# One exponential over two key blocks, four output buffers, one register load a unit, and prefix sums in a transformer block with routed experts

## The diff under test

- The exponential over the third and fourth key block of a pair is one instruction of 768 columns; it waits for the scores of both blocks.
- The second stage has four output buffers instead of two; GpSimd scatters the first two tiles of a unit once VectorE's first addition is done, not both.
- TensorE reads the four expert numbers of a unit ahead of the unit, not one ahead of each tile.
- The ranks of the positions are made of prefix sums on VectorE and three products, instead of fourteen products; the second half of the FFN's bias is folded in later in the first iteration.
- The output projection does its products with high parts for both halves of a bank before those with low parts. The first units of the second stage are normalized in another order, and two loads of the start are waited for later.

```diff
         def exps(b, p):
-                for kc in range(NT):
-                    until(act, sT_ready, b, NT * p + kc + 1)
+                for kc, n in ((0, 4 * P), (1, 4 * P), (2, 6 * P)):
+                    banks = 2 if kc == 2 else 1
+                    until(act, sT_ready, b, NT * p + kc + banks)
                     if kc % 2 == 0 and p >= 4 and p % 2 == 0:
                         until(act, ctx_half, b, p - 4 + kc // 2 + 1)
-                    n = 4 * P if kc < NT - 1 else 2 * P
-                    nc.scalar.activation(probs[:, p % 4, 4 * P * kc:4 * P * kc + n], score_bank[kc][:, 0:n],
-                                         ACT.Exp, scale=SCALE).then_inc(exp_done, 1)
+                    nc.scalar.activation(probs[:, p % 4, 4 * P * kc:4 * P * kc + n],
+                                         score_banks[:, 512 * kc:512 * kc + n],
+                                         ACT.Exp, scale=SCALE).then_inc(exp_done, banks)
...
-                pool.wait_ge(p2_out, 2 * n + (P2_LEAD + 2))
-                apart(pool, "Pool")
                 for j in range(RUN):
+                    if j % 2 == 0:
+                        pool.wait_ge(p2_out, 2 * n + (P2_LEAD + 1 + j // 2))
+                        apart(pool, "Pool")
                     nc.gpsimd.indirect_dma_start(
-                        out, bass.IndirectOffsetOnAxis(ap=scatter_rows[:, i % 2, j:j + 1].bitcast(U32), axis=0),
-                        rows_out[i % 2][:, j, :], None,
-                        bounds_check=NB * L - 1, oob_is_err=False).then_inc(p2_scatter[i % 2], 16)
+                        out, bass.IndirectOffsetOnAxis(ap=scatter_rows[:, i % NOUT, j:j + 1].bitcast(U32), axis=0),
+                        rows_out[i % NOUT][:, j, :], None,
+                        bounds_check=NB * L - 1, oob_is_err=False).then_inc(p2_scatter[i % NOUT], 16)
...
             unit_sqrt(0, 0)
+            unit_norm(0, 0)
             unit_sqrt(1, 1)
-            unit_norm(0, 0)
-            unit_sqrt(2, 2)
             unit_norm(1, 1)
             unit_copy(0, 0)
+            unit_sqrt(2, 2)
...
-                nc.vector.tensor_tensor(r_onehot, r_cand, spread(r_small[:, 1, :]), ALU.is_equal).then_inc(route_dve, 1)
+                link(nc.vector.tensor_tensor(r_onehot, r_cand, spread(r_small[:, 1, :]), ALU.is_equal))
+                nc.vector.memset(r_cand[:, 0, :], 0.0)
+                link(nc.vector.tensor_copy(r_cand[:, 1, :], r_onehot[:, 0, :]))
+                link(nc.vector.tensor_tensor(r_cand[:, 2, :], r_cand[:, 1, :], r_onehot[:, 1, :], ALU.add))
+                link(nc.vector.tensor_tensor(r_cand[:, 3, :], r_cand[:, 2, :], r_onehot[:, 2, :], ALU.add))
+                nc.vector.tensor_tensor(r_groups, r_cand[:, 3, :], r_onehot[:, 3, :], ALU.add).then_inc(route_dve, 1)
+                dve.wait_ge(route_dve, 1)
...
             def unit_out(n, i, n0):
-                if not (isinstance(n, int) and n < 2):
-
-                    dve.wait_ge(p2_scatter[i % 2], n0 * (16 * RUN // 2) + 16 * RUN * (i // 2))
+                if not (isinstance(n, int) and n < NOUT):
+
+                    dve.wait_ge(p2_scatter[i % NOUT], n0 * (16 * RUN // NOUT) + 16 * RUN * (i // NOUT))
...
             def route_ranks():
                 pe.wait_ge(route_dve, 1)
-                for c in range(NT):
-                    for c2 in range(c + 1):
-                        mm(ffn_bank[0][:, NE * c:NE * c + NE], const("before") if c2 == c else const("ones"),
-                           r_onehot[:, c2, :], start=c2 == 0, stop=c2 == c)
-                for c in range(NT):
-                    last = mm(ffn_bank[0][:, NE * NT:NE * NT + NE], const("ones"), r_onehot[:, c, :], start=c == 0,
-                              stop=c == NT - 1)
-                last.then_inc(route_mm, 1)
+                ranks = ffn_bank[0][:, 0:NE * NT]
+                mm(ranks, const("before"), r_onehot.rearrange("p c e -> p (c e)"), start=True, stop=False)
+                mm(ranks, const("ones"), r_cand.rearrange("p c e -> p (c e)"), start=False, stop=True)
+                mm(ffn_bank[0][:, NE * NT:NE * NT + NE], const("ones"), r_groups, start=True, stop=True).then_inc(route_mm, 1)
...
                     if b is not None and m == MAX_AT:
                         max_transposes(b, 0)
-                    if c is None and m == 1:
-                        hidden_bias(1)
...
                     scores_T(b, 0, (2, 3))
                     max_transposes(b, 1)
+                    if c is None:
+                        hidden_bias(1)
...
             def project_out(c, u):
                 until(pe, cTh_done, c, KD)
-                for s in range(2):
-                    cols = slice(P * (2 * u + s), P * (2 * u + s) + P)
-                    last = split_product(score_bank[2 + u][:, D * s:D * s + D], [
-                        (cn_h[:, k, cols], cn_l[:, k, cols], wo_h[:, k, :], wo_l[:, k, :]) for k in range(KD)],
-                        rows=True, low=lambda: until(pe, cTl_done, c, KD))
+                for low in range(2):
+                    if low and u == 0:
+                        until(pe, cTl_done, c, KD)
+                    for r in range(2):
+                        rows = slice(P * (2 * u + r), P * (2 * u + r) + P)
+                        terms = [(cn_l[:, k, rows], wo_h[:, k, :]) for k in range(KD)] if low else \
+                            [(cn_h[:, k, rows], w[:, k, :]) for w in (wo_h, wo_l) for k in range(KD)]
+                        for i, (lhsT, rhs) in enumerate(terms):
+                            last = mm(score_bank[2 + u][:, D * r:D * r + D], lhsT, rhs,
+                                      start=not low and i == 0 and r == 0, stop=bool(low) and i == KD - 1 and r == 1,
+                                      skip_group_check=True)
...
             def unit_products(n, i):
+                _, experts = nc.values_load_multi_w_load_instructions(
+                    unit_expert[0:1, bass.ds(n * RUN, RUN)], engines=[mybir.EngineType.PE], min_val=0, max_val=NE - 1)
                 pe.wait_ge(p2_copied, n * KD + KD)
                 pe.wait_ge(p2_out, 2 * n + (P2_LEAD - 2))
                 nT = p2_T[i % 2]
                 for j in range(RUN):
-                    e = pe.value_load(unit_expert[0:1, bass.ds(n * RUN + j, 1)], min_val=0, max_val=NE - 1)
+                    e = experts[j]
```

More of the change, by code:

```diff
@@ L55 @@
 DEPTH = 8
+NOUT = 4
 NUNIT = -(-(-(-(L + NE * (SLOTS - 1)) // SLOTS)) // RUN)
@@ L109, in sem @@
             return ctx.enter_context(nc.semaphore(name))
-        score_bank = [ctx.enter_context(nc.psum_tensor(f"score_bank{i}", [P, 512], F32)) for i in range(4)]
+        score_banks = ctx.enter_context(nc.psum_tensor("score_banks", [P, 4 * 512], F32))
+        score_bank = [score_banks[:, 512 * i:512 * i + 512] for i in range(4)]
         ffn_bank = [ctx.enter_context(nc.psum_tensor(f"ffn_bank{i}", [P, 512], F32)) for i in range(2)]
@@ L171, in build @@
         row_index = sb("row_index", [P, (NUNIT + 5) * RUN], I32)
-        scatter_rows = sb("scatter_rows", [P, 2, RUN], I32)
+        scatter_rows = sb("scatter_rows", [P, NOUT, RUN], I32)
         y_rows = sb("y_rows", [P, NT], I32)
@@ L201, in build @@
         b1_mm = sem("b1_mm")
+        b1_done = sem("b1_done")
         route_mm = sem("route_mm")
@@ L313, in build @@
         P2_LEAD = 4
-        p2_scatter = [sem(f"p2_scatter{i}") for i in range(2)]
+        p2_scatter = [sem(f"p2_scatter{i}") for i in range(NOUT)]
         HL = NE * KD * D
@@ L341, in build @@
         assert len(rows_in) == DEPTH
-        rows_out = [x_b2, x2]
+        rows_out = [x_b2, x2] + [staged[:, HL + unit_cols * i:HL + unit_cols * (i + 1)].rearrange("p (j d) -> p j d", j=RUN)
+                                 for i in range(2)]
+        assert 2 * unit_cols == NE * D
         unit_normed = [normed, x1]
@@ L364, in col @@
             return v.rearrange("(m p) -> p m", p=P)
-        NFIRST, NLOAD = 12, 8
+        NFIRST, NLOAD = 10, 10
         x_rows = x.rearrange("b (t p) d -> b p t d", p=P)
@@ L384, in _ @@
                     .then_inc(first_loaded, 16)
-            for i, v in enumerate((ln1_w, ln1_b, ln2_w, ln2_b)):
+            for i, v in enumerate((ln1_w, ln1_b)):
                 sp.dma_start(ln_col[:, i, :], col(v, KD), allow_slow_non_contiguous=True).then_inc(first_loaded, 16)
@@ L389, in _ @@
             sp.dma_start(cst, consts).then_inc(loaded, 16)
+            for i, v in enumerate((ln2_w, ln2_b)):
+                sp.dma_start(ln_col[:, 2 + i, :], col(v, KD), allow_slow_non_contiguous=True).then_inc(loaded, 16)
             sp.dma_start(wo_raw, Wo.rearrange("(k p) n -> p k n", p=P)).then_inc(loaded, 16)
@@ L675, in _ @@
                 scatter(NUNIT - TAIL + i, i)
-            for i in range(2):
-                pool.wait_ge(p2_scatter[i], 16 * RUN * (NUNIT // 2))
+            for i in range(NOUT):
+                pool.wait_ge(p2_scatter[i], 16 * RUN * len(range(i, NUNIT, NOUT)))
         @block.scalar
```

(28 more changed lines are left out.)

## The computation

```python
x = x + attn_block(layernorm(x))        # 16 heads of 16, causal, window of 128 keys, then an FFN of 1024 with gelu
x = x + routed_ffn(layernorm(x))

# routed_ffn: the expert (one of 8) of a row depends on the row's position alone
scores = pe @ sign(tile_sigs).T          # 512 x 8
idx = argmax(scores, axis=-1)            # one expert for each of the 512 positions
y = x @ W[idx].T + b[idx]                # 256 x 256 weights of the chosen expert
```

## Where the time went without the edit

| | before |
|---|---|
| median of three runs | 2343.55 us (2343.43 to 2343.89) |
| profiled execution's own time | 2342.44 us |
| its span in the trace | 2340.7 us |
| TensorE matmuls busy | 2265.2 us (97%) |
| TensorE weight loads busy | 1829.7 us (78%) |
| VectorE busy | 1676.0 us (72%) |
| ScalarE busy | 1203.1 us (51%) |
| GpSimd busy | 1418.7 us (61%) |
| TensorE's share of the chain that ended last | 83% |
| granted TensorE clock, mean | 0.983 |

### Its profile

One profiled execution on the slowest core, in us unless ns is written; L12 is line 12 of the kernel. 1 busy time (PEld: TensorE's weight loads), 2 busy tenths in 40 slices (PEclk: granted clock), 3 DMA queues, 4 the chain that ended last, 5 costly groups with the idle time before them and its releaser, 6 DMA issues.

```text
span 2340.7 us, 54857 instructions
## 1 busy us (share of the span) xinstructions
PE 2265.2 (97%) x15488; PEld 1829.7 (78%) x15489; DVE 1676.0 (72%) x4896; ACT 1203.1 (51%) x2204; POOL 1418.7 (61%) x2357
## 2 busy tenths in 40 slices
PE   7799999999999999999999999999999999997997
PEld 6577788887888878788887788878788887776775
DVE  5877777777777777777777777777777777744664
ACT  2455554545555555554545555555554545544654
POOL 3456665556665566665556665566665556652766
PEclk7899999999999999999999999999999999998999
DMA  6334455445444444455455534444455445433552
GB/s 171 56 79 98 93 106 109 103 106 109 106 88 96 95 95 95 93 107 109 103 106 109 106 88 96 95 95 95 93 106 109 103 106 109 97 70 129 191 186 96
DMA packets 153805, 246.03 MB, mean 105 GB/s; under 512 B 36258, under 2 KB 96034, under 8 KB 153762
## 3 DMA queue, kind: packets, MB, share of 16 engines
q1 hardware_dynamic: 141092, 211.96, 42.8%
q0 software_dynamic: 12672, 33.58, 4.1%
HBM read 58.76 MB, written 52.43 MB: 48 GB/s over the span
## 4 chain that ended last, share of the span: by engine, by line
PE 83%; DVE 5%; issue 5%; ACT 3%; POOL 2%; DMA 1%; SPq 1%; DVEq 0%; POOLq 0%; ACTq 0%
PE ffn_bank L1329 23%; PE ffn_bank L1481 17%; PE score_bank L1432 9%; PE score_bank L1498 8%; PE mix_bank L1517 8%; PE mix_bank L1329 4%; PE score_bank L1329 3%; PE score_bank L1362 2%; PE ffn_bank L1689 2%; ACT probs L736 1%; PE mix_bank L1441 1%; PE score_bank L1689 1%; DVE cn_l L991 1%; PE mix_bank L1388 1%; DVE nT_l L991 1%
## 5 line engine op out<-in xcount | busy, mean ns | idle before, releaser
L736 ACT ACTIVATE probs<-score_bank 128x512 f32<-128x512 f32 (+1 forms) x1024 | 480.1, 555 | 183.0 <-PE score_bank L1498 182.9
L612 POOL TENSOR_SCALAR_AFFINE_SELECT probs<-probs 128x256 f32<-128x256 f32 x1280 | 567.3, 485 | 10.3 <-ACT probs L736 10.1
L1481 PE MATMUL ffn_bank<-w,hidden 128*128 128x256 f32 x2048 | 501.3, 381 | 0.0
L1481 PEld LDWEIGHTS ffn_bank<-w,hidden 128*128 128x128 f32 x2048 | 365.4, 190 | 39.9
L1088 DVE TENSOR_REDUCE row_max<-score_bank 128x2 f32<-128x256 f32 x1024 | 381.9, 414 | 0.0
L1081 DVE COPY_PREDICATED score_bank<-wraps_half,score_bank 128x128 f32<-128x128 uint32 x1024 | 250.3, 290 | 141.8 <-PE score_bank L1432 135.7
L721 ACT ACTIVATE hidden<-ffn_bank,b_col 128x512 f32<-128x512 f32 x256 | 176.2, 688 | 324.5 <-PE ffn_bank L1329 324.5
L1025 DVE COPY_PREDICATED probs<-wraps,v_ones 128x256 f32<-128x256 uint32 x512 | 284.0, 619 | 80.0 <-ACT probs L736 79.6
L1432 PE MATMUL score_bank<-k_stack,q_pad 96*128 96x192 f32 (+2 forms) x2048 | 322.7, 288 | 13.7 <-DVE row_max L1088 10.4
L1432 PEld LDWEIGHTS score_bank<-k_stack,q_pad 96*128 96x128 f32 x2048 | 297.5, 196 | 45.0 <-DVE row_max L1088 8.5
L1498 PE MATMUL score_bank<-q_pad,k_stack 98*128 98x512 f32 (+1 forms) x1024 | 317.8, 411 | 0.7 <-ACT probs L736 0.5
(11 more groups left out here) (200 smaller groups left out, 4010.2 us busy)
## 6 DMA issues: line engine op xcount, KB each, us to landing
q_pad<-q_h SPq DMA_DIRECT2D x512, 128.0 KB, 2.4
k_stack<-k_h SPq DMA_DIRECT2D x512, 64.0 KB, 2.0
q_pad<-q_l SPq DMA_DIRECT2D x256, 128.0 KB, 2.4
attended<-shape_constants SPq DMA_DIRECT2D x32, 544.0 KB, 10.1
x_in<-in_L_attn_x SPq DMA_DIRECT2D x32, 512.0 KB
k_stack<-k_l SPq DMA_DIRECT2D x256, 64.0 KB, 2.0
hidden<-attended SPq DMA_DIRECT2D x18, 512.0 KB, 4.0
ctxT<-attended SPq DMA_DIRECT2D x8, 512.0 KB, 4.1
```

Of the source, the lines that this page charges most:

```text
L612: done = nc.gpsimd.affine_select(out=block[:, s], in_=block[:, s], compare_op=ALU.is_ge, fill=0.0, base=0 if sign == 1 else WINDOW - P, pa ...
L736: nc.scalar.activation(probs[:, p % 4, 4 * P * kc:4 * P * kc + n], score_bank[kc][:, 0:n], ACT.Exp, scale=SCALE).then_inc(exp_done, 1)
L1481: last = mm(bank[:, D * (t % 2):D * (t % 2) + D], hidden[:, m, P * t:P * t + P], w2[:, m, :], start=m == 0, stop=m == NM - 1)
```

## Expected

TensorE, its matmuls busy for 97% of the span, was taken to bound the kernel. The terms 12 + 2 + 2 + 6 + 2 = 24 us less gave 2320 us, range 2305 to 2334.

## Timing with the edit

New time over old: 1.0033, so close to no change.

The kernel became slower. The changed kernel takes 2351.94 us (median of 6 runs, 2350.31 to 2354.2), the kernel before 2344.07 us beside it (2343.43 to 2345.2): a ratio of 1.0033, 95% interval 1.0023 to 1.0044, 7.9 us more. The profiled execution took 2351.56 us.

A forecast was written before the change was run, and what follows sets the result against it.

The forecast's parts named there:

- the steady part: Steady iterations: same work on TensorE; merged exponential and the projection's new order counted as 2 us less in all.
- TensorE's weight loads wait only 46.9 us for exponentials: Steady iterations: these waits total 46.9 us in 256 pairs, 0.18 us each, while ScalarE already waits 183 us for scores.
- the third bank comes free later, the fourth earlier: Score banks under the merged exponential: opposite shifts in release, counted within the 2 us less in all.
- the other outcome: Merged exponential holds the third bank longer: 0.15 us in each of 256 pairs, 38 us, about 2360 us; slower: 0.06.
- 12 us less: Second stage: four buffers and early register load take most of the waits away; scatters on GpSimd, 174 us, limit next.
- the 15.1 us that TensorE's transposes waited for normalized rows: Second stage: VectorE's scatter waits make ScalarE normalize late, so transposes wait 15.1 us; most of it would go.
- VectorE's 27.6 us of waiting for scatters: Second stage: VectorE waits 27.6 us for scatters to leave one of two output buffers, delaying statistics of coming units.
- the single reads: Second stage: expert registers leave 16.0 us of idle weight loading, much of it hidden; early load takes most away.
- The first iteration: Rank products fall from 5.8 us to about 1, VectorE's sums add about 1, bias products find slack: 6 us less.
- The stage's earlier start: Second stage starts earlier: 2 us gained.
- The earlier last scatters: Last scatters of the second stage leave earlier: 2 us gained.
- The projection's order: Output projection in the steady iterations: its new order was counted within the 2 us less in all.

## Afterwards

### Why the prediction was wrong

**The main cause.** The forecast was 2320 us; the kernel took 2351.94 us, 7.9 us more than the kernel before beside it (2344.07). The cause is the merged exponential: one instruction over the third and fourth block frees the third PSUM bank later than two instructions did, and TensorE's scores of the next pair wait for that bank. With two exponentials put back and the rest of the change kept, the kernel took 2336.3 us, 0.28% less than the kernel before (2342.9 us in that comparison); with the merged exponential alone added to the kernel before it took 2354.6 us, 0.46% more. The steady iteration, from its first gelu to the next one's, took 63.87 us with two exponentials and 64.3 to 64.4 us with the merged one, both times. Over 31 iterations the traces of the changed kernel and of the one before differ by 15.6 us; the first iteration and the edges of the second stage gained about 10.5 us, and the units of the second stage lost 3.7.

**The step that failed.** The forecast put the steady part, the iterations with the merged exponential and the projection's new order, at "2 us less", on the ground that TensorE's weight loads wait only 46.9 us for exponentials and that "the third bank comes free later, the fourth earlier". The first half took the waits that were there as a bound on what could change; they rose by 22 us. The second half named the mechanism and set its two sides against each other. They do not cancel. The third bank came free later at both places that lost time, by 0.22 us ahead of pair 2 (pairs count from 0) and by 0.53 us ahead of pair 7; the fourth came free only 0.06 us earlier at the one and 0.26 us later at the other (0.14 us of both figures at pair 7 is the time already lost at pair 2). And TensorE fills the banks in order, so a later third bank holds up the fourth block too. The forecast named the other outcome with this very mechanism, a third bank held longer, at 0.15 us in each of 256 pairs, 38 us, and gave "slower" a chance of 0.06. Measured, the cost is 0.46 us an iteration, about 0.06 us a pair on average, and falls on two pairs of eight only, those whose four blocks TensorE sends in one go while the exponentials of the pair before still run: 0.17 us at pair 2, 0.34 us at pair 7. In the other pairs the bank is free by the time TensorE comes to it; in four of them other work stands between the scores.

**What the merge was to save.** In the costliest groups of the profile's page ScalarE's exponentials fell from 480.1 to 461.5 us busy, 18.6 us or 0.07 us a pair. Even that is mostly overlap: where ScalarE runs a pair's exponentials back to back, from the start of one pair's to the next pair's takes 1.71 us before and 1.69 us after. And ScalarE was busy for 51% of the span and waited 183 us for scores, so time spared there had little to give the kernel. The Trainium skill, on the page "Perfetto Trace Analysis", section "Optimizing Scalar/DVE Operations", has the rule the other way round: "If Scalar/Vector aren't saturated, but are causing bubbles on other engines, breaking up instructions may allow work to be completed sooner." This trace agrees: splitting the instruction gave the 0.46 us an iteration back.

**Late release and late start.** With two exponentials that both wait for the fourth block's scores, the iteration took 63.97 us, where it took 64.33 with the merged one and 63.87 with two that do not wait. So 0.36 of the 0.46 us come from the bank held until the end of the longer instruction, and 0.10 from the later start.

**The second stage.** Forecast: 12 us less by four buffers and the early register read. Measured: a unit (four tiles of 128 rows) went from 5.56 to 5.67 us, 3.7 us more over 32 units. Three things were wrong in that step.

First, the 15.1 us that TensorE's transposes waited for normalized rows were read as a loss spread over the units. The list of waits (us in total, times, longest) shows one wait of 14.8 us, at the stage's start. Before:

```profile
PE mix_bank L1336 <- ACT normed L806: 15.1, 2, 14.8
```

After:

```profile
PE mix_bank L1351 <- ACT normed L815: 10.6, 1, 10.6
```

Second, VectorE's 27.6 us of waiting for scatters were not on the path. Before, VectorE waited 28.4 + 23.0 us for products beside 14.6 + 13.0 for scatters, 79.0 us in all; with four buffers, but one register read ahead of each tile as before, it waited 21.9 + 19.0 + 18.3 + 16.9 = 76.1 us for products alone. The wait got another name, and a unit took 5.55 us, as before. There was little for buffers to give: from 2160 to 2310 us TensorE's matmuls were busy for 148.2 of 150 us before and for 146.9 with four buffers and single reads, against 136.3 with four reads at once. (The ends of matmuls are modelled, so this is a sign and no proof.)

Third, the single reads were counted as a cost that one load would remove. Four numbers read in one load make the unit slower: with single reads put back, all else kept, it fell from 5.67 to 5.55 us and the span by 4.1 us, and all three kernels timed with four reads have units of 5.67 to 5.68 us, all three with single reads 5.53 to 5.56. The records of TensorE's sequencer for the line of the read say why (min/median/max ns). Before:

```profile
L1685 PEldq FUSED_REGOPS  x264: 46/151/165, 2141.5 to 2327.3; - x132
L1685 PEldq TENSOR_LOAD <-unit_expert x136: 297/306/737, 2141.6 to 2327.0; - x136
```

After:

```profile
L1703 PEldq FUSED_REGOPS  x168: 46/146/165, 2147.2 to 2331.9; - x168
L1703 PEldq SEQ_ASSERT  x136: 18/18/32, 2148.1 to 2332.1; - x136
L1703 PEldq TENSOR_LOAD <-unit_expert x34: 328/337/571, 2147.3 to 2330.4; - x34
```

The loads became a quarter as many, but each number still has its register operation of 0.15 us and its assertion, and in the unit shown below these pairs start 0.28 us apart, 1.1 us for four. Now all four stand ahead of the unit's first product, with only the transposes before them to hide behind. Where the transposes came late, the weight loads stood idle for 1.11 us. After:

```profile
2255.75 0.86 PEld L1351 LDWEIGHTS mix_bank<-ident,normed 128*128 128x128 f32 x8 [0.26 <-ACT normed L815]
2257.72 0.19 PEld L1712 LDWEIGHTS score_banks<-k_stack,all_ones 128*128 128x128 f32 x1 [1.11 <-issue]
```

In the kernel before, at such a place:

```profile
2247.99 0.85 PEld L1336 LDWEIGHTS mix_bank<-ident,normed 128*128 128x128 f32 x8 [0.73 <-ACT normed L806]
2249.09 0.19 PEld L1687 LDWEIGHTS score_bank<-k_stack,all_ones 128*128 128x128 f32 x1 [0.25 <-issue]
```

That the unit is slowed by the four reads is shown by putting single reads back; that the loop over VectorE's statistics and ScalarE's normalization brings the transposes late is argued from the timeline. With the statistics of three of a unit's four tiles left out, the unit took 5.49 us with four reads at once and 5.45 us with single reads, less of a gain with four reads than the 0.5 us that loop had promised, and the reads still stood open. So what brings the transposes late, and what sets a unit of 5.55 us, stays open.

**What was right.** The first iteration: 6 us forecast, 5.1 measured, by 1.2 us of products in place of 5.8, by the bias products moved into slack and by the two loads waited for later (these were not run apart). The stage's earlier start: 2 us forecast, 3.2 + 1.5 measured, of which no run takes the 3.2 apart. The earlier last scatters: 2 forecast, 0.7 measured.

**The projection's order** was forecast to do next to nothing, and did. TensorE runs through it 0.36 us faster: from 1066.90 us to the next work at 1070.22 before, from 1069.92 to 1072.88 after. It loses this again at the transposes of the second layer norm, and with two exponentials put back and the new order kept the iteration took 63.87 us, as before. TensorE's timeline before:

```profile
1066.90 0.51 PE L1329 MATMUL score_bank<-wo_h,cn_h 128*128 128x256 f32 x2
...
1070.22 2.75 PE L1481 MATMUL ffn_bank<-w,hidden 128*128 128x256 f32 x12
...
1075.43 1.27 PE L1441 MATMUL mix_bank<-ident,normed 128*128 128x128 f32 x8
```

After:

```profile
1069.92 0.51 PE L1432 MATMUL score_banks<-wo_h,cn_h 128*128 128x256 f32 x2
...
1072.88 2.75 PE L1504 MATMUL ffn_bank<-w,hidden 128*128 128x256 f32 x12
...
1078.09 1.63 PE L1464 MATMUL mix_bank<-ident,normed 128*128 128x128 f32 x8
```

The eight transposes take 1.63 us instead of 1.27: over the whole kernel their weight loads waited 23.3 us for GpSimd's normalized rows, where they waited 12.8 before. With the new order and two exponentials it was 23.1 us, with the old order and the merged exponential 13.2, so the wait comes with the new order: about 0.34 us in each of 31 iterations, what the order gains. By the timeline the chain of these rows starts with a VectorE addition that stands behind VectorE's head maxima: it started 2.26 us after the projection's first product in both kernels (1069.16 and 1072.18 us), though the projection ended earlier in one. The gain became a wait.

### What to carry to other kernels

In these kernels an instruction that reads several buffers frees them all when its last column is done, here the first of two banks 0.22 us later. Before merging two into one, look at who refills the first buffer and what stands between: leave it split on an engine that is not the limit and that others wait for (here the merge cost 0.46 us an iteration and saved ScalarE 0.02 us a pair where it was busy). A merge on an engine that is the limit was not run here.

A sum of waits is not a gain. Read the count and the longest one first (15.1 us here was one wait of 14.8), and ask what the engine would wait for next (27.6 us of waiting for scatters turned into waiting for products).

Work of a sequencer hides behind what its engine still has to run; gathered in one place it can outlast that, as the four register reads of a unit did (0.12 us a unit more than single reads).

### What the runs showed of the hardware that was not expected

Two exponentials in a row overlap: one of 512 columns lasts 0.60 us and one of 256 columns 0.38 us, but back to back the next instruction starts 0.48 and 0.26 us after them, 0.74 us for both; one of 768 columns lasts 0.82 us and lets the next one start after 0.72 us.

Reading four numbers into TensorE's registers took 337 ns (median) where one took 306; the register operations behind the load, about 0.15 us and an assertion for each number, did not become fewer, and with them each number took 0.28 us: from the load to the first product's weights it took 1.85 us with four numbers (2255.87 to 2257.72 us; about 0.2 us of it are the waits ahead of the products, which now stand behind the read and found nothing to wait for) and 0.75 us with one (2248.34 to 2249.09).
